# Attention halves cut by channel chunk, the last tile's p times v, copy and projection cut in two, and new orders on every engine

### Which function is being tuned?

```python
h = einsum('bmi,oi->bmo', concat(mean_of_4_frames, fourier), W) + b
q, k, v = split(layernorm(h) @ w_qkv + b_qkv)        # 16 heads of 16 channels
s = q @ k.T / 4                                      # 63 x 63 for each head
keep the 6 largest s of each row; attn = softmax(s)  # the others become 0
h = h + (attn @ v) @ w_out + b_out
x_int = clip(round(layernorm(h) / scale), -127, 127)
h = h + (x_int * scale) @ (ternary_weight - 1).T + bias
```

### What does the change do?

Half i of the heads is now channel chunk i with all four row groups, for the scores' copies, the mask's halves, the transposes and exp. For tile 3 alone, pv, its copy and its projection are split by chunk, so that each of their halves needs only one half of exp; the last half of the projection signals. `tokp:3` moves ahead of `tok:1`; `fill:1` has 1 matmul and not 8. On VectorE the constants of the scale (`scl`) are made before st1:0, frames of tile 3's second chunk come over from GpSimd, hn:3 comes before max:1, cut:1 and den:1 before z:0, z:11 before max:2, and qf:0 and the statistics of tile 2 are placed otherwise in the end. ScalarE and TensorE have new orders to go with that. The case of scores that are read from PSUM without a copy, which no tile used, is taken out.

```diff
-FILL = (30, 8, 4, 6)
+FILL = (30, 1, 4, 6)
...
 ORDERS = {
     "pool": """
-        frames:0 frames:1 frames:2 frames:3 frames:31 hb:0 hb:1 hb:2 tern:0 h2b:0 hb:3 h2b:1 h2b:2 h2b:3
+        frames:0 frames:1 frames:2 frames:3 hb:0 hb:1 hb:2 hb:3 tern:0 h2b:0 h2b:1 h2b:2 h2b:3
     """,
     "act": """
-        lv1:0 rs1:0 h:0 hnT:0 lv1:1 rs1:1 qk:0 qk:01 hnT:1 h:1 s:0 lv1:2 s:01 rs1:2 qk:1 qk:11 hnT:2 lv1:3
-        etop:0 s:1 h:2 s:11 qk:2 ln:0 rs1:3 qk:21 etop:1 v:0 v:1 s:2 hnT:3 ln:1 s:21 pT:0 h:3 qk:3 qk:31
-        pT:01 pT:1 etop:2 s:3 s:31 pT:11 ln:2 oT:0 etop:3 oT:1 v:2 pT:2 ln:3 pT:21 v:3 oT:2 lsc:0 pT:3 lv2:0
-        pT:31 rq:0 lv2:1 rq:1 oT:3 lv2:2 rq:2 xic:0 lv2:3 rq:3 xic:1 h2:3 xic:2 xic:3
+        lv1:0 rs1:0 h:0 hnT:0 lv1:1 rs1:1 qk:0 qk:01 hnT:1 h:1 s:0 lv1:2 s:01 rs1:2 qk:1 qk:11 hnT:2 lsc:0
+        lv1:3 etop:0 rs1:3 s:1 s:11 h:2 qk:2 hnT:3 ln:0 qk:21 etop:1 v:0 h:3 ln:1 qk:3 s:2 s:21 pT:0 qk:31
+        pT:01 pT:1 s:3 s:31 pT:11 etop:2 v:1 ln:2 oT:0 v:2 etop:3 oT:1 pT:2 ln:3 pT:21 v:3 oT:2 pT:3 lv2:0
+        rq:0 pT:31 lv2:1 oT:3 rq:1 oT:31 lv2:2 rq:2 xic:0 lv2:3 rq:3 xic:1 xic:2 h2:3 xic:3
     """,
     "dve": """
-        frames:01 st1:0 mv1:0 frames:11 hn:0 st1:1 mv1:1 hn:1 frames:21 scl:0 st1:2 mv1:2 max:0 hn:2 max:01
-        st1:3 mv1:3 ztop:0 cut:0 den:0 max:1 max:11 shift:0 ztop:1 z:0 hn:3 z:01 den:1 cut:1 shift:1 z:1
-        max:2 z:11 max:21 ztop:2 cut:2 den:2 max:3 max:31 shift:2 ztop:3 z:2 z:21 den:3 cut:3 shift:3 h2:0
-        z:3 z:31 st2:0 mv2:0 h2:1 st2:1 mv2:1 h2:2 qf:0 qf:1 xi:0 st2:2 mv2:2 xi:1 st2:3 mv2:3 qf:2 xi:2
-        qf:3 xi:3 y:0 y:1 y:2 y:3
+        frames:01 scl:0 st1:0 mv1:0 frames:11 hn:0 st1:1 mv1:1 hn:1 frames:21 st1:2 mv1:2 frames:31 max:0
+        hn:2 max:01 st1:3 ztop:0 mv1:3 cut:0 hn:3 den:0 max:1 max:11 shift:0 ztop:1 cut:1 den:1 z:0 shift:1
+        z:01 z:1 z:11 max:2 max:21 ztop:2 cut:2 max:3 den:2 max:31 shift:2 ztop:3 z:2 den:3 z:21 cut:3
+        shift:3 h2:0 z:3 z:31 h2:1 st2:0 st2:1 mv2:0 mv2:1 qf:0 h2:2 st2:2 mv2:2 qf:1 xi:0 xi:1 st2:3 mv2:3
+        qf:2 xi:2 qf:3 xi:3 y:0 y:1 y:2 y:3
     """,
     "pe": """
-        warm:0@5 fill:0@5 tokp:0@0 tok:0@0 tok:01@0 fill:1@5 tokp:1@7 tokp:2@2 tok:1@7 fill:2@5 tok:11@7
-        hnT:0@6 fill:3@5 tokp:3@0<tok:0 qk:0@4 qk:01@5 hnT:1@1 tok:2@2 tok:21@2 s:0@3 qk:1@1 qk:11@7<tok:1
-        tok:3@0 tok:31@0 hnT:2@1<qk:1 s:1@3 qk:2@1 qk:21@7 v:0@5<s:1 v:1@6 s:2@1 pT:0@7 hnT:3@5<v:0
-        pT:01@6<v:1 qk:3@5 qk:31@3<s:2 pT:1@7<pT:0 v:2@5<qk:3 s:3@1 pv:0@0 pT:11@7<pT:1 v:3@2<s:3 pv:1@4
-        proj:0@1 pT:2@6 pT:21@3 proj:1@5<v:2 pv:2@7 pT:3@1 pT:31@0 proj:2@3 pv:3@7 res:3@6 ffc:0@0 proj:3@6
-        xiT:0@3 ffc:1@4 ffc:2@2 xiT:1@5 ff:0@0 ffc:3@3 xiT:2@1 ff:1@4 xiT:3@5 ff:2@2 ff:3@3
+        warm:0@6 fill:0@6 tokp:0@5 tok:0@5 tok:01@5 fill:1@6 tokp:1@0 tokp:2@7 tokp:3@1 tok:1@0 fill:2@6 tok:11@0
+        hnT:0@2 fill:3@6 qk:0@4 qk:01@2 hnT:1@6 tok:2@7 tok:21@7 s:0@2 qk:1@6 qk:11@0<tok:1 tok:3@1
+        tok:31@1 hnT:2@6<qk:1 s:1@2 qk:2@0 qk:21@6 hnT:3@2<s:1 v:0@4 qk:3@7 v:1@0 s:2@3<v:0 pT:0@1<tok:3
+        qk:31@2 pT:01@7<qk:3 pT:1@1<pT:0 pT:11@6 s:3@2 v:2@1<pT:1 pv:0@7 v:3@3<s:3 pv:1@5 proj:0@6 pT:2@7
+        pT:21@5<pv:1 proj:1@0 pv:2@1 pT:3@5 pT:31@6 proj:2@3 pv:3@7 res:3@4 pv:31@2 proj:3@4 proj:31@4
+        xiT:0@2 ffc:0@0 ffc:1@3 xiT:1@5 ff:0@0 xiT:2@6 ffc:2@2 ff:1@3 xiT:3@1 ff:2@2 ffc:3@4<proj:3 ff:3@4
 """,
 }
...
-        prT = sb("prT", [P, T, PARTS, RPP, CH, P])
+        prT = sb("prT", [P, T, CH, ROWS, P])
...
-        def scores_in_psum(t, i):
-
-            first = banks["s", t, 0] + RPP * i
-            return ps[:, first:first + RPP, 0:CH * P]
+        def scores_in_psum(t, c):
+
+            first = banks["s", t, 0]
+            return ps[:, first:first + ROWS, c * P:(c + 1) * P]
...
+        split = {t for name, t, i, _, _ in order(ORDERS["pe"]) if name == "pv" and i}
+
+        def pieces_to(t, i):
+
+            return sum(CH if earlier in split else 1 for earlier in range(t)) + i + 1
...
             def copy_oT(t, i):
 
-                act.wait_ge(oT_ps, t + 1)
-                for c in range(CH):
-                    last = nc.scalar.activation(oT[:, t, c, :], chunks_in_psum("pv", t)[:, c, :], ACT.Identity,
+                act.wait_ge(oT_ps, pieces_to(t, i))
+                for c in (i,) if t in split else range(CH):
+                    last = nc.scalar.activation(oT[:, t, c, :], chunks_in_psum("pv", t, i)[:, c, :], ACT.Identity,
                                                 bias=v_bias[:, c:c + 1])
                 last.then_inc(oT_done, 1)
...
                 until(z_done, parts_to(t, i))
-                for r in range(RPP):
-                    for c in range(CH):
-                        at = P * (CH * r + c)
-                        pair = slice(2 * (CH * r + c), 2 * (CH * r + c) + 2)
-                        here = in_psum("pT", t, i)[:, at:at + P]
-                        nc.tensor.matmul(here, z[:, t, i, pair, :].rearrange("p a n -> p (a n)"), ident,
-                                         is_transpose=True, start=True, stop=False)
-                        last = nc.tensor.matmul(here, cut[:, t, i, pair, :].rearrange("p a n -> p (a n)"), minus_big[:, :],
-                                                start=False, stop=True)
+                for r in range(ROWS):
+                    pair = slice(2 * r, 2 * r + 2)
+                    here = in_psum("pT", t, i)[:, P * r:P * r + P]
+                    nc.tensor.matmul(here, z[:, t, i, pair, :].rearrange("p a n -> p (a n)"), ident,
+                                     is_transpose=True, start=True, stop=False)
+                    last = nc.tensor.matmul(here, cut[:, t, i, pair, :].rearrange("p a n -> p (a n)"), minus_big[:, :],
+                                            start=False, stop=True)
                 last.then_inc(pT_ps, 1)
...
             def weigh_v(t, i):
 
                 until(v_done, t + 1)
-                until(pT_done, PARTS * (t + 1))
-                for c in range(CH):
+                until(pT_done, parts_to(t, i if t in split else PARTS - 1))
+                for c in (i,) if t in split else range(CH):
                     for b in range(2):
                         for r in range(ROWS):
                             last = nc.tensor.matmul(
-                                in_psum("pv", t)[32 * r:32 * r + 32, c * P + 64 * b:c * P + 64 * b + 64],
+                                in_psum("pv", t, i)[32 * r:32 * r + 32, c * P + 64 * b:c * P + 64 * b + 64],
                                 v[:, t, b, ROWS * c + r, :, :].rearrange("p a d -> p (a d)"),
-                                prT[:, t, r // RPP, r % RPP, c, 64 * b:64 * b + 64], start=True, stop=True)
+                                prT[:, t, c, r, 64 * b:64 * b + 64], start=True, stop=True)
...
             def project(t, i):
                 until(out_w_in, 16)
-                until(oT_done, t + 1)
-                for c in range(CH):
+                until(oT_done, pieces_to(t, i))
+                chunks = (i,) if t in split else range(CH)
+                for c in chunks:
                     last = nc.tensor.matmul(in_psum("proj", t)[:, 0:D], oT[:, t, c, :], wo[:, c, :],
                                             start=(c == 0 and t not in summed), stop=(c == CH - 1))
-                last.then_inc(ao_ps, 1)
+                if chunks[-1] == CH - 1:
+                    last.then_inc(ao_ps, 1)
```

More of the change, by code:

```diff
@@ L97, in audio_tower @@
     ROWS = 4
-    RPP = ROWS // PARTS
+    assert PARTS == CH
     assert D == 2 * P and 2 * HD == 32 and 0 < TOP < 8
@@ L280, in audio_tower @@
         by_scalar = {t for name, t, _, _, _ in order(ORDERS["act"]) if name == "qfa"}
-        copied = sorted({t for name, t, _, _, _ in order(ORDERS["act"]) if name == "s"})
         raised = {t for name, t, _, _, _ in order(ORDERS["pe"]) if name == "ffc"}
         summed = {t for name, t, _, _, _ in order(ORDERS["pe"]) if name == "res"}
[L287 to L305, removed]
+        split = {t for name, t, i, _, _ in order(ORDERS["pe"]) if name == "pv" and i}
+        def pieces_to(t, i):
+            return sum(CH if earlier in split else 1 for earlier in range(t)) + i + 1
         block = ctx.enter_context(nc.Block())
@@ L448, in copy_s @@
                 act.wait_ge(s_ps, t + 1)
-                nc.scalar.activation(s[:, t, i].rearrange("p (r g) n -> p r (g n)", r=RPP),
+                nc.scalar.activation(s[:, t, i].rearrange("p (r g) n -> p r (g n)", r=ROWS),
                                      scores_in_psum(t, i), ACT.Copy).then_inc(s_done, 1)
@@ L462, in exp_pT @@
                 act.wait_ge(pT_ps, parts_to(t, i))
-                nc.scalar.activation(prT[:, t, i].rearrange("p r c n -> p (r c n)"), in_psum("pT", t, i), ACT.Exp, scale=SCALE)\
+                nc.scalar.activation(prT[:, t, i].rearrange("p r n -> p (r n)"), in_psum("pT", t, i), ACT.Exp, scale=SCALE)\
                     .then_inc(pT_done, 1)
             def copy_oT(t, i):
```

(26 more changed lines are left out.)

### What did one profiled run look like?

How to read it: one execution, slowest core, us unless ns; L and a number is a source line. 1 busy time by engine, 2 the same in 40 slices (tenths; PEclk the granted TensorE clock), 3 DMA queues, 4 the chain that set the end, 5 groups by cost and what they waited for, 6 DMA issues and landing times.

```text
span 50.7 us, 1509 instructions; the slowest of 8 cores (50.0 to 50.7 us)
## 1 busy us (share of the span) xinstructions
PE 44.6 (88%) x578; PEld 33.7 (66%) x578; DVE 35.5 (70%) x136; ACT 33.9 (67%) x100; POOL 16.7 (33%) x29
## 2 busy tenths in 40 slices
PE   3999749999998996999999999999999999988300
PEld 2337628676995892899877987878868967742000
DVE  1006000844698399999998999999999869888700
ACT  4500007355399899899999999985897974588000
POOL 5948005308594065049200000000009945005000
PEclk9999999999999999999999999999999999999965
DMA  0397898999996000000000000000000000000660
GB/s 0 129 312 96 181 326 307 373 286 322 268 396 234 3 0 0 0 0 19 0 6 0 0 0 0 13 0 0 0 0 13 0 0 0 0 0 0 202 212 0
DMA packets 2930, 4.69 MB, mean 93 GB/s; under 512 B 331, under 2 KB 1004, under 8 KB 2924
## 3 DMA queue, kind: packets, MB, share of 16 engines
q1 hardware_dynamic: 2924, 4.61, 30.4%
HBM read 4.08 MB, written 0.52 MB: 91 GB/s over the span
## 4 chain that ended last, share of the span: by engine, by line
PE 58%; ACT 14%; DMA 10%; DVE 8%; SPq 2%; issue 2%; DVEq 0%
PE ps L687 10%; DMA pos<-in_w_pos 10%; PE ps L727 8%; PE ps L699 8%; PE ps L756 6%; ACT k L431 6%; PE ps L711 5%; PE ps L666 5%; PE ps L671 4%; PE ps L729 4%; PE ps L740 3%; DVE qf L603 3%; ACT q L429 2%; ACT s L449 2%; PE ps L651 2%; DVE y L621 2%
## 5 line engine op out<-in xcount | busy, mean ns | idle before, releaser
L359 POOL TENSOR_TENSOR h2b<-h,bias_rows 128x256 f32<-128x256 f32 x4 | 4.0, 994 | 17.9 <-DVE h L585 14.3
L545 DVE MAX8 top<-s 128x8 f32<-128x63 f32 x64 | 8.6, 210 | 0.9 <-ACT s L449 0.9
L687 PE MATMUL ps<-hnT,wqk 128*128 128x128 f32 x64 | 8.2, 281 | 0.0
L687 PEld LDWEIGHTS ps<-hnT,wqk 128*128 128x128 f32 x64 | 7.4, 191 | 0.9 <-issue 0.7
L431 ACT ACTIVATE k<-ps,bk_par,cst 128x128 f32<-128x128 f32 x16 | 6.7, 486 | 0.0
L727 PE MATMUL ps<-cst,z 128*128 128x128 f32 x32 | 6.3, 284 | 0.0
L275 POOL TENSOR_TENSOR X<-X 128x256 f32<-128x256 f32 x5 | 3.7, 736 | 6.4 <-DMA X<-in_x 6.4
L729 PE MATMUL ps<-minus_big,cut 128*128 128x128 bf16 x32 | 5.8, 219 | 0.0
L577 DVE TENSOR_TENSOR z<-s,shift 128x504 f32<-128x504 f32 x8 | 5.2, 675 | 0.0
L727 PEld LDWEIGHTS ps<-cst,z 128*128 128x128 f32 x32 | 4.5, 140 | 0.9 <-issue 0.2
L463 ACT ACTIVATE prT<-ps 128x512 f32<-128x512 f32 x8 | 4.8, 618 | 0.4 <-PE ps L729 0.3
(11 more groups left out here) (71 smaller groups left out, 85.3 us busy)
## 6 DMA issues: line engine op xcount, KB each, us to landing
X<-in_x SPq DMA_DIRECT2D x8, 256.0 KB, 5.9
wqk<-in_w_qk SPq DMA_DIRECT2D x2, 256.0 KB, 6.1
out<-y SPq DMA_DIRECT2D x4, 128.0 KB, 2.3
wtok<-in_w_tok SPq DMA_DIRECT2D x1, 256.0 KB, 5.1
wv<-in_w_v SPq DMA_DIRECT2D x1, 256.0 KB, 7.4
wo<-in_w_out SPq DMA_DIRECT2D x1, 256.0 KB, 7.6
tern_i<-in_w_ffn SPq DMA_DIRECT2D x1, 256.0 KB, 7.7
bias_rows<-in_b_rows SPq DMA_DIRECT2D x1, 256.0 KB, 8.9
```

Source lines behind the costliest of these rows:

```text
L545: last = nc.vector.max(out=top8[:, t, i, g, :], in_=score_keys(t, i)[:, g // per_bank, g % per_bank, :])
L687: last = nc.tensor.matmul(chunks_in_psum("qk", t, c)[:, o, :], wqk[:, c, ci, o, :], hnT[:, t, ci, :], start=(ci == 0), stop=(ci == CH - 1))
```

### What were the times without the change?

| what | value |
|---|---|
| time, median of 3 runs (lowest to highest) | 52.71 us (52.58 to 52.78) |
| the profiled execution's own time | 52.47 us |
| its span, slowest core (all cores) | 50.7 us (50.0 to 50.7) |
| busy in that span: TensorE matmuls | 44.6 us (88%) |
| VectorE | 35.5 us (70%) |
| ScalarE | 33.9 us (67%) |
| GpSimd | 16.7 us (33%) |
| DMA queue of the loads and stores | 30.4% of 16 engines' span |
| mean granted TensorE clock of the cores | 0.978 to 1.000 |

### What was predicted before the run?

TensorE, almost never resting, was taken as the bound, with VectorE having to keep up. Gains of 0.4 us at the start and 0.3 us at the end off 52.7 gave 52.0 us, within 51.5 to 52.6.

### Faster or slower?

The kernel now needs 0.8% more time.

The changed kernel takes 53.2 us (median of 20 runs), the kernel before 52.7 us (20 runs). The ratio is 1.008, with a 95% interval of 1.0056 to 1.0103: slower by about 0.42 us. Some executions of every kernel run slower as a whole, with a lower granted clock on some cores; every ratio here compares the others alone, and where a kernel has too few of them no ratio is given. The profiled execution took 52.86 us, its spans 50.1 to 51.1 us.

What follows compares the result with a forecast made beforehand.

Steps and rivals of the forecast that it cites:

- The start: Before the first queries: seven fill matmuls fewer and tile 3's position product moved away; queries start about 0.4 us earlier.
- The middle: Tile 0's z, behind a mask and a sum, ready near 26.1 us when TensorE wants it: hardly any wait, no gain.
- The end: Tile 3's split p times v and projection save about 0.3 us; its second exp stands behind two small ScalarE steps.
- tile 2's statistics: On VectorE near the end: one scaling fills the projection wait, so tile 2 comes out about a microsecond sooner.
- The strongest way to slower: TensorE waits for tile 0's later z, ScalarE passes it on; a microsecond lost makes 53.0 us; slower 0.10.

### Why the prediction of 52.0 us missed

I forecast 52.0 us, 0.7 us less than before, from 0.4 us at the start, nothing in the middle and 0.3 us at the end; the changed kernel took 53.2 us, 0.42 us more than before (ratio 1.008, interval 1.0056 to 1.0103).

**The start (0.4 us less, by seven constant matmuls fewer and a product taken from in front of the first queries): borne out, as closely as can be told.** With the old start put back into the changed kernel the ratio rose from 1.008 to 1.0171, or 0.48 us, give or take 0.25. The traces have the first queries 0.42 us sooner and the first maximum on VectorE 0.29 us sooner than before; over the traces of all kernels it is 0.2 us. On two of the eight cores some is lost where the products of tile 2 wait for their load (0.30 and 0.39 us).

**The middle ("hardly any new wait, and nothing gained"): this step failed, and it is the cause of the loss.** The forecast followed only tile 0's z, later by a mask and a sum, to the moment when TensorE wants it. That was right as far as it went (z at 8.38 us after the first maximum for 6.81, and TensorE waited 0.17 us for it on the slowest core). What it did not follow was everything that had to be moved to make room, and it put the new order of GpSimd, which the diff has and the words on the change leave out, at nothing without a reason. From the first maximum to the last y the changed kernel takes 31.26 us for 30.49, 0.77 us more: 0.38 by tile 0's projection, 0.21 more by tile 3's transposes, 0.18 more by tile 2's projection. Three things make it up:

1. Small steps stand in the wrong place in two lists. ScalarE copies tile 1's values and takes tile 2's logarithm before the copy on which tile 0's projection waits, so TensorE rests 0.41 us; tile 3's exponentials stand behind tile 2's value copy, and tile 2's second z behind the sum of those exponentials. Moving five words of the two lists (the logarithm behind that copy, the exponentials and tile 1's copy ahead of the value copy, the z ahead of the sum), and nothing else, brought tile 3's transposes 0.21 us forward and the last y 0.39 us (ratio 1.0047, interval 0.9999 to 1.0096).
2. GpSimd's last residual sum was put ahead of the conversion of the ternary weights, which so slid from 23 to 27 us, out from beside the maxima and onto three z (the scores less their shift). These took 2.27 us for 1.86, and the shift ahead of them, beside that residual sum, 0.72 us for 0.17. Undoing this alone made VectorE 0.94 us faster at tile 2's mask and the last y only 0.10 us, since VectorE then waited 0.31 and 0.34 us for ScalarE. The ratio stayed at 1.0074.
3. GpSimd's first sum for the second residual ran between tile 3's two z, which took 1.80 us for 1.27, and tile 2's projection came 0.18 us later for it. With the five words moved this went away on seven of the eight cores, which is the rest of their 0.39 us. On the eighth it stayed, and the last y came at 31.19 us there for 30.87 on the others. No run took this sum away from the changed kernel by itself.

With the five words moved and GpSimd's old order put back the kernel took 52.58 us, ratio 0.9969 (0.994 to 0.9999): 0.65 of the 0.77 us were gone, 0.48 of them by tile 3's transposes and 0.17 with the third collision. The main cause of the measured outcome is thus the order of the small steps on ScalarE and VectorE together with GpSimd's operations running beside z; the first two hide each other, since TensorE waits now for the copy and now for the z. How much each is worth by itself has no single answer: as edits the five words gave more (0.39 us against 0.10), but 0.18 of that was a collision gone. The remaining 0.12 us were not isolated.

**The end (0.3 us less, by tile 3's split p times v and projection): the split worked, the term came out as zero.** The 0.3 us had no working behind them. As forecast, tile 2's statistics came a microsecond sooner after the start of its projection (1.80 us for 2.80), and as forecast that did not matter. But from tile 2's projection to the last y both kernels take 7.97 us. The split of tile 3 was needed to stay even: with it undone in the changed kernel the end grew by 0.53 us (ratio 1.0164, interval 1.0108 to 1.0221). By the trace that is because tile 3's second exp had been put behind two ScalarE steps of tile 0's layernorm, which wait there for VectorE. I had named these two steps but not their wait for their input, 0.40 us. No run put the exp back ahead of them.

**The strongest way to slower** was TensorE waiting for tile 0's z with ScalarE, nearly full, passing it on, at 53.0 us. The time came close, but by luck: the wait was not at that z but at a copy on ScalarE eight microseconds later, and came from the order of ScalarE's list, not from the z.

### What carries over to other kernels?

When an order is changed while two engines are busy almost throughout (here TensorE for 10.00 and VectorE for 9.80 of 10 us), follow the step that moves and every step that makes room for it: for each word that changes its place ask what the engine waits for there and who waits behind it. A step costs the wait for its input as well as its own length. An idle engine's work has a place too: put GpSimd's operations beside VectorE instructions that they do not slow, and look for the cost in the length of VectorE's instructions, as its idle time will not show it. If undoing one suspect frees 0.9 us in the middle and 0.1 us at the end, look for a second cause before you drop the first. And read what an edit changed elsewhere before its gain is put down to it: here nearly half of what five words on ScalarE and VectorE gained was a GpSimd operation that went behind two z and no longer between them.

### What did the runs show of the hardware?

GpSimd and VectorE held each other up in some instructions and not in others. Beside the ternary conversion three z (subtractions of two SBUF tensors) took 2.27 us for 1.86 and the conversion 2.03 us for 1.49; a shift of 16 columns took 0.72 us for 0.17 beside a GpSimd sum. VectorE counted as busy in all of it. Beside maxima, which read one tensor, the conversion took its 1.49 us and sixteen maxima about 2.1 us, with or without it. The Trainium skill, SBUF — State Buffer, section "Who interferes with whom", has a VectorE instruction with two SBUF inputs contend with a GpSimd instruction that reads SBUF, and one with a single SBUF input (outside the two-port modes) not; these traces agree.

How long the loser waits differs. By the same page of the Trainium skill, section "SBUF: two separate sides", whichever of the two starts first has the port pair for the whole instruction and the other fully blocks. The GpSimd sums fit: one that takes 0.73 us alone held the second of two z back by 0.54 us. The conversion does not: it takes 1.49 us alone, but the three z beside it lost 0.41 us in all, all of it in the second one (1.09 us for 0.67 in core 4), and the third ran its usual 0.67 us although it started at 28.56 us, before the conversion's recorded end at 28.98. Here the measurement decides.

Who goes first when both are waiting was not settled. GpSimd's first sum for the second residual comes 0.16 to 0.18 us after the start of tile 3's first z in every kernel but the one in which it was made to come later. In the changed kernel it took 1.09 us and the second z was held (1.80 us for the pair), on all eight cores, and so with GpSimd's old order put back alone. In the kernel before, and with the five words and GpSimd's order both put back, it let both z pass (1.27 us) and took 1.69 us, again on all eight. With the words moved alone it let both pass on seven cores and held the second on one. What made the difference no run tried.

The granted clock played no part: it was 1.00 on all cores from 17 to 45 us in the traces of the kernel before and of the changed one.
